# An expert layer's slots in halves of 128: pairs on full tiles, odd halves on half tiles beside them

### Which function is being tuned?

```python
xn = _layernorm(x, axis=-1)
s = einsum(scan(sigmoid(log_A), einsum(xn, B_w) + B_b), C_w) + C_b
logits = einsum('bsh,he->bse', xn, Wr) + br
routing_weights, expert_indices = top_k(logits, 2); routing_weights = softmax(routing_weights)
gate, up = einsum('bsh,ehi->besi', xn, W1), einsum('bsh,ehi->besi', xn, W3)     # H 256, I 512, E 8
y = einsum('besi,eih->besh', silu(gate) * up, W2)
out = x + s * silu(einsum('bse,besh->bsh', c, y))                                # c: weights of the two experts
```

### Which lines change?

Slots are rounded up to halves of 128 instead of 256. Two halves of one expert form a pair, and 64 pair tiles run as full tiles did. Up to seven halves are left over, one per expert; each runs as a half tile with weights of its own, one in the course of each group of eight pair tiles. A half tile has the tokens as the stationary operand and the weights as the moving one, so its hidden activations are transposed in between. It uses PSUM bank 6 alone. Its own weight buffers lie where x chunks 4 to 15 lay; these chunks are loaded a second time after the last half tile. GpSimd now works out a plan (which tile switches expert, which column of slots a tile reads, which expert a half tile has), the gathers copy their indices by it, and ScalarE issues the weight loads, with the expert number read from the plan. Loops are unrolled by eight tiles. Seven of the tiles before are gone.

```diff
-SLOT_TILES = EXP_TILES * TW // P
-SLOTS = SLOT_TILES * P
+PAIR_TILES = 2 * T // TW
+ODD_TILES = E - 1
+SLOT_TILES = 2 * PAIR_TILES + ODD_TILES + 1
+GROUP = 8
+assert PAIR_TILES == GROUP * (ODD_TILES + 1)
+SWITCH_AT, COLUMN_AT, PAIR_EXPERT_AT, ODD_EXPERT_AT, SWITCHES_AT, PLAN = 0, PAIR_TILES, 136, 145, 153, 154
+LOADED_AGAIN = range(4, 16)
...
+            for n in range(3):
+                if n == 2:
+                    eng.wait_ge(rows_zeroed, 16 * (ZERO_PARTS + 2))
+                load_w(eng, n, 0).then_inc(raw_loaded[n], 16)
+
+
+            eng.wait_ge(odd_stored, 16 * ODD_TILES)
+            for c in LOADED_AGAIN:
+                load_x(c)
...
-            tile_no = iota_f[:, 0:EXP_TILES]
-            link(eng.tensor_scalar(pool_t, tile_no, starts[:, 1:2], None, ALU.is_equal))
-            for e in range(2, E):
-                link(eng.tensor_scalar(pool_u, tile_no, starts[:, e:e + 1], float(e), ALU.is_equal, ALU.mult))
-                link(eng.tensor_tensor(pool_t, pool_t, pool_u, ALU.add))
-            eng.tensor_copy(new_expert[:, :], pool_t).then_inc(tiles_ready, 1)
+            eng.wait_ge(pairs_ready, 1)
+
+            def count(out, numbers, limits):
+
+                n = numbers.shape[1]
+                each = compared[:, 0:n * E].rearrange("p (n e) -> p n e", e=E)
+                link(eng.tensor_tensor(each, numbers.unsqueeze(2).broadcast_to([P, n, E]),
+                                       limits.unsqueeze(1).broadcast_to([P, n, E]), ALU.subtract))
+                link(eng.tensor_scalar(each, each, 0.0, 1.0, ALU.max, ALU.min))
+                link(eng.tensor_tensor(each[:, :, 0:4], each[:, :, 0:4], each[:, :, 4:8], ALU.add))
+                link(eng.tensor_tensor(each[:, :, 0:2], each[:, :, 0:2], each[:, :, 2:4], ALU.add))
...
+            far = 1000.0
+            link(eng.iota(plan_no, [[1, EXT + 1]], base=0, channel_multiplier=0, allow_small_or_imprecise_dtypes=True))
+            link(eng.tensor_scalar(odd_of, pairs, -2.0, None, ALU.mult))
+            link(eng.tensor_tensor(odd_of, odd_of, halves_of, ALU.add))
+            link(eng.tensor_scalar(odd_from, odd_of, -far, far, ALU.mult, ALU.add))
+            link(eng.tensor_tensor(odd_from, odd_from, pair_ends, ALU.add))
+            link(eng.memset(odd_from[:, E - 1:E], far))
+            count(odds_until, plan_no[:, 1:EXT + 1], odd_from)
+            columns = plan_f[:, COLUMN_AT:COLUMN_AT + PAIR_TILES]
+            link(eng.tensor_scalar(columns, plan_no[:, 0:PAIR_TILES], 2.0, None, ALU.mult))
+            link(eng.tensor_tensor(columns, columns, odds_until[:, 0:PAIR_TILES], ALU.add))
+
+            link(eng.tensor_tensor(pair_starts, pair_ends, pairs, ALU.subtract))
...
+            link(eng.memset(first_at[:, 0:1], far))
+            count(switches, plan_no[:, 0:PAIR_TILES + 1], first_at)
+            now, just_now = switches[:, 1:PAIR_TILES + 1], switches[:, 0:PAIR_TILES]
+            switched = plan_f[:, SWITCH_AT:SWITCH_AT + PAIR_TILES]
+            link(eng.tensor_tensor(switched, now, just_now, ALU.subtract))
...
+            link(eng.tensor_copy(plan_f[:, SWITCHES_AT:SWITCHES_AT + 1], switch_of[:, E - 1:E]))
+            for a, b in ((SWITCH_AT, COLUMN_AT + PAIR_TILES), (PAIR_EXPERT_AT, PAIR_EXPERT_AT + E + 1), (SWITCHES_AT, SWITCHES_AT + 1)):
+                eng.tensor_copy(plan[:, a:b], plan_f[:, a:b]).then_inc(plan_ready, 1)
...
             eng.tensor_tensor(token_step, token_step, trash, ALU.subtract).then_inc(token_step_ready, 1)
 
+            def odd_plan():
+
+                link(eng.memset(odds_before[:, 0:1], 0.0))
+                for e in range(1, E):
+                    link(eng.tensor_tensor(odds_before[:, e:e + 1], odds_before[:, e - 1:e], odd_of[:, e - 1:e], ALU.add))
...
+                link(eng.tensor_tensor(expert_of, odd_of, place, ALU.mult))
+                link(eng.memset(expert_of[:, E - 1:E], 0.0))
...
+                    eng.tensor_copy(plan[:, a:b], plan_f[:, a:b]).then_inc(odd_plan_ready, 1)
+
+            def tokens(i):
+                return [bass.IndirectOffsetOnAxis(ap=token_at[:, 2 * i + t:2 * i + t + 1], axis=0) for t in range(2)]
+
+            def odd_tokens(j):
+                return tokens(PAIR_TILES + j // 2)[j % 2]
+
             def gather(i):
-                for t in range(2):
-                    eng.indirect_dma_start(out=xg[:, i % XG_RING, t, :], out_offset=None, in_=xn_rows,
-                                           in_offset=bass.IndirectOffsetOnAxis(ap=token_idx[:, 2 * i + t:2 * i + t + 1], axis=0))\
+                column = planned(eng, COLUMN_AT + i, SLOT_TILES - 2)
+                link(eng.tensor_copy(token_at[:, 2 * i:2 * i + 2], token_idx[:, bass.ds(column, 2)]))
+                for t, rows in enumerate(tokens(i)):
+                    eng.indirect_dma_start(out=xg[:, i % XG_RING, t, :], out_offset=None, in_=xn_rows, in_offset=rows)\
                        .then_inc(xg_loaded[i % XG_RING], 16)
+
+            def odd_gather(j):
+                column, at = planned(eng, COLUMN_AT + PAIR_TILES + j, SLOT_TILES - 1), 2 * PAIR_TILES + j
+                link(eng.tensor_copy(token_at[:, at:at + 1], token_idx[:, bass.ds(column, 1)]))
+                eng.indirect_dma_start(out=odd_xg[:, :], out_offset=None, in_=xn_rows, in_offset=odd_tokens(j)).then_inc(odd_xg_loaded, 16)
+
...
+                if i % GROUP == 0 and i:
+                    eng.wait_ge(odd_stored, 16 * (i // GROUP))
+                elif i:
                     eng.wait_ge(y_stored[(i - 1) % Y_RING], 32 * ((i - 1) // Y_RING + 1))
-                for t in range(2):
-                    eng.indirect_dma_start(out=y_rows,
-                                           out_offset=bass.IndirectOffsetOnAxis(ap=token_idx[:, 2 * i + t:2 * i + t + 1], axis=0),
-                                           in_=y_sb[:, i % Y_RING, t, :], in_offset=None, bounds_check=T + TW - 1, oob_is_err=True,
-                                           compute_op=ALU.add)\
-                       .then_inc(y_stored[i % Y_RING], 16)
-
+                for t, rows in enumerate(tokens(i)):
+                    add_rows(rows, y_sb[:, i % Y_RING, t, :]).then_inc(y_stored[i % Y_RING], 16)
+
+            def odd_scatter(j):
+                last = GROUP * j + GROUP - 1
+                wait_apart(eng, odd_y_ready, j + 1)
+                eng.wait_ge(y_stored[last % Y_RING], 32 * (last // Y_RING + 1))
+                add_rows(odd_tokens(j), odd_y[:, :]).then_inc(odd_stored, 16)
...
+
+            def load_next(n, switch):
+
+                e = planned(eng, PAIR_EXPERT_AT + switch, E - 1)
+                wait_apart(eng, w_low[n], switch)
+                load_w(eng, n, e).then_inc(raw_loaded[n], 16)
+
+            def high_if(switch, n):
+
+                with eng.If(switch > 0):
+                    eng.wait_ge(raw_loaded[n], switch * 16 + 16)
                     high(n)
+                    for m in ((), (0, 1), (2,))[n]:
+                        load_next(m, switch + 1)
 
...
+            def odd_load(j):
+
+                wait_apart(eng, odd_plan_ready, 2)
+                if not isinstance(j, int) or j:
+                    wait_apart(eng, odd_w_low, 3 * j)
+                e = planned(eng, ODD_EXPERT_AT + j, E - 1)
+                for n in range(3):
+                    load_w(eng, n, e, odd_raw).then_inc(odd_raw_loaded, 16)
+
+            def odd_high(j, n):
+                eng.wait_ge(odd_raw_loaded, 48 * j + 48)
+                eng.activation(w_part(n, 0, odd_W), raw_part(n, odd_raw), ACT.Copy).then_inc(odd_w_high, 1)
+
+            def odd_piece(n, j):
+
+                if n == 4:
+                    eng.wait_ge(odd_xT_psum, j + 1)
+                    eng.activation(odd_xh[:, :], ps_odd[:, 0:KD * P], ACT.Copy).then_inc(odd_xh_ready, 1)
+                elif n in (5, 6):
+                    eng.wait_ge(odd_up_psum, 2 * j + (n - 4))
+                    eng.activation(odd_h[:, (n - 5) * D:(n - 4) * D], ps_odd[:, 0:D], ACT.Silu).then_inc(odd_silu_ready, 1)
+                elif n == 7:
+                    eng.wait_ge(odd_hT_psum, j + 1)
+                    eng.activation(odd_hh[:, :], ps_odd[:, :], ACT.Copy).then_inc(odd_hh_ready, 1)
+
+            def odd_keep_y_low(j):
+
+                eng.wait_ge(odd_weighed, j + 1)
+                eng.wait_ge(odd_done, j + 1)
...
+
+            def expert_step(i, n, y=True, gate=True, xT=True, odd=None, odd_ended=None):
+
+                r = n % 2
                 if y:
...
-                return eng.value_load(new_expert[0:1, bass.ds(i, 1)], min_val=0, max_val=E - 1)
-
-            def low_if(e, n):
-
...
+
+            odd_slot = slice(2 * PAIR_TILES, 2 * PAIR_TILES + 1)
+
+            def odd_low(j, n):
+                eng.wait_ge(odd_w_high, 3 * j + (n + 1))
+                eng.tensor_tensor(w_part(n, 1, odd_W), raw_part(n, odd_raw), w_part(n, 0, odd_W).bitcast(f32), ALU.subtract).then_inc(odd_w_low, 1)
+
+            def odd_piece(n, j):
+
+                if n == 4:
```

(189 more changed lines are left out.)

287 lines of the change are left out of this document (194 added, 93 removed).

### What does the profiler show before the change?

How to read it: one execution, slowest core, us unless ns; L and a number is a source line. 1 busy time by engine, 2 the same in 40 slices (tenths; PEclk the granted TensorE clock), 3 DMA queues, 4 the chain that set the end, 5 groups by cost and what they waited for, 6 DMA issues and landing times.

```text
span 829.0 us, 17062 instructions
## 1 busy us (share of the span) xinstructions
PE 798.3 (96%) x5609; PEld 716.9 (86%) x5609; DVE 508.3 (61%) x1081; ACT 372.2 (45%) x658; POOL 438.5 (53%) x345
## 2 busy tenths in 40 slices
PE   2999979999999999999999999999999999999997
PEld 1554449999999999999999999999999999998786
DVE  6878954565767666567656455456565655454586
ACT  3884143444545444445445444345454544443340
POOL 4632241665665765666665665665666666643100
PEclk9999999999999999999999999999999999999999
DMA  9989731333544433334434433334454343332895
GB/s 296 341 259 319 121 96 46 58 64 58 129 68 105 86 64 57 56 63 90 100 66 109 78 64 62 53 62 89 101 113 90 64 63 64 51 45 32 253 367 204
DMA packets 88206, 93.35 MB, mean 113 GB/s; under 512 B 15282, under 2 KB 79540, under 8 KB 88180
## 3 DMA queue, kind: packets, MB, share of 16 engines
q0 software_dynamic: 27264, 37.39, 27.6%
q1 hardware_dynamic: 51476, 55.32, 20.8%
q10 hardware_dynamic: 9440, 0.34, 1.0%
HBM read 48.66 MB, written 44.37 MB: 112 GB/s over the span
## 4 chain that ended last, share of the span: by engine, by line
PE 88%; DVE 8%; DMA 2%; issue 1%; ACT 1%; POOL 0%; POOLq 0%; DVEq 0%; SPq 0%
PE bank L1133 16%; PE bank L1132 16%; PE bank L1134 16%; PE bank L1162 16%; PE bank L1163 8%; PE bank L1206 5%; PE bank L1121 4%; PE bank L1034 3%; DVE xnT L797 2%; PE bank L998 2%; DVE stats L666 1%; PE bank L1010 1%; DVE xnT L809 1%; PE bank L1202 1%; DMA x_sb<-L_attn_x 1%
## 5 line engine op out<-in xcount | busy, mean ns | idle before, releaser
L424 POOL DMA_INDIRECT y_rows<-y_sb,token_idx x142 | 230.4, 1623 | 217.7 <-DVE y_sb L875 178.8
L1132 PE MATMUL bank<-xh,W_sb 128*128 128x256 f32 x1136 | 318.8, 281 | 3.1 <-DVE xl L852 3.1
L1133 PE MATMUL bank<-xh,W_sb 128*128 128x256 f32 x1136 | 319.3, 281 | 0.0
L1134 PE MATMUL bank<-xl,W_sb 128*128 128x256 f32 x1136 | 318.3, 280 | 0.0
L863 DVE TENSOR_TENSOR hbuf<-hbuf,bank 128x512 f32<-128x512 f32 x142 | 97.6, 687 | 216.8 <-PE bank L1134 216.8
L1132 PEld LDWEIGHTS bank<-xh,W_sb 128*128 128x128 f32 x1136 | 214.9, 189 | 6.7 <-issue 3.5
L1133 PEld LDWEIGHTS bank<-xh,W_sb 128*128 128x128 f32 x1136 | 214.6, 189 | 0.0
L1134 PEld LDWEIGHTS bank<-xl,W_sb 128*128 128x128 f32 x1136 | 213.7, 188 | 0.0
L1162 PE MATMUL bank<-W_sb,hh 128*128 128x512 f32 x568 | 209.4, 407 | 0.0
L415 POOL DMA_INDIRECT xg<-xn_rows,token_idx x142 | 165.6, 1166 | 67.4 <-issue 43.0
L1163 PE MATMUL bank<-W_sb,hl 128*128 128x256 f32 x568 | 159.6, 281 | 0.0
(11 more groups left out here) (157 smaller groups left out, 640.4 us busy)
## 6 DMA issues: line engine op xcount, KB each, us to landing
raw<-L_ffn_W SPq DMA_DIRECT2D x24, 512.0 KB, 4.0
x_sb<-L_attn_x SPq DMA_DIRECT2D x16, 512.0 KB, 6.8
xn_rows<-h_sb SPq DMA_DIRECT2D x16, 512.0 KB, 5.5
y_rows<-xnT SPq DMA_DIRECT2D x4, 2048.0 KB, 16.8
yy<-y_rows SPq DMA_DIRECT2D x16, 512.0 KB, 8.8
out<-x_sb SPq DMA_DIRECT2D x15, 512.0 KB, 7.5
xg<-xn_rows,token_idx POOLq DMA_INDIRECT x142, 3.0
y_rows<-y_sb,token_idx POOLq DMA_INDIRECT x142, 3.8
```

What stands on the lines that cost most here:

```text
L424: eng.indirect_dma_start(out=y_rows, out_offset=bass.IndirectOffsetOnAxis(ap=token_idx[:, 2 * i + t:2 * i + t + 1], axis=0), in_=y_sb[:, i ...
L1132: eng.matmul(part, high, x_h, start=k == 0, stop=False)
L1133: eng.matmul(part, low, x_h, start=False, stop=False)
L1134: last = eng.matmul(part, high, x_l, start=False, stop=k == KD - 1)
```

### How long did it take before?

| | before |
|---|---|
| median of 3 runs | 830.58 us |
| profiled execution, its own time | 830.82 us |
| span of the profile | 829.0 us |
| TensorE matmul busy | 798.3 us (96%) |
| TensorE weight load busy | 716.9 us (86%) |
| VectorE busy | 508.3 us (61%) |
| ScalarE busy | 372.2 us (45%) |
| GpSimd busy | 438.5 us (53%) |
| chain that ended last, by engine | PE 88%, DVE 8%, DMA 2% |
| granted TensorE clock, mean | 0.995 |

### What happened to the run time?

Run time went down by 1.7%.

The changed kernel took 816.43 us, the median of 4 runs (815.59 to 818.63), against 830.58 us. The ratio is 0.9831, with a 95% interval of 0.9809 to 0.9853, so it is 14 us faster. The profiled execution's span went from 829.0 to 813.8 us.

A forecast was written before the change was run, and what follows sets the result against it. The prediction took TensorE to bound the expert stage. From 830.6 us it took 28 for the tiles and added 4 for the start and 4 for ScalarE's waits and splits: 810.6 us, predicted as 811, range 803 to 822 us.

The forecast's parts named there:

- Seven full tiles out, seven half tiles in: -28 us: Expert stage, bound by TensorE: seven full tiles (62.3 us) leave, seven half tiles (34.3 us) come in, giving back 28 us.
- left for transposes: TensorE's full tile: about 0.45 us left for four transposes, after 5.6 us of matmuls and 2.8 us of down pairs.
- The plan on GpSimd: +4 us: Before the first gather: plan takes 30 to 38 us, ends about when needed; index copies and slower one-hots included, 4 us lost.
- the slower one-hots: VectorE's one-hots beside GpSimd's plan: slower, counted with the index copies in the start's loss of about 4 us.
- Waits of ScalarE for VectorE before each weight load: Expert stage: ScalarE waits for VectorE's low part, plus half tiles' splits; mostly hidden, half a microsecond per set, 4 us.
- The second load of x is free: End of the expert stage: the second load of x (6 MB) falls under the last seven tiles and costs nothing.
- The strongest way to slower: Each weight set, ScalarE held at semaphores, stops TensorE 2.5 us: 35 us, about 838 us; slower by over 0.2%: 0.05.

The follow-up runs named there:

- the run that removed the stalls described below: The changed kernel with the pair tiles' weight loads issued by SyncE and ScalarE's loop over groups of eight tiles fully unrolled, together; 809.30 us, ratio 0.9740.

### Why was the prediction right, and where it was off?

The forecast was 811 us, 803 to 822; the time was 816.4 us. The direction and the main term held, and two costs against it were too small.

*Seven full tiles out, seven half tiles in: -28 us.* Held, and it is the main cause of the measured outcome. TensorE sets the expert stage before and after. A full step takes 8.92 us, so 62.4 us left. A half tile lengthens its group of eight steps by 5.0 us (4.9 were forecast), so 35.0 came in: -27.4 us. The stage took 622.87 us before, so 595.5 us are due; it took 595.37 us in the run that removed the stalls described below. With all half tiles left out the kernel took 783.9 us, so they are worth 33 us by the time and 31 us by the length of the expert stage. That is less than 35.0, mainly because the kernel without them stalled longer at one switch of weights, and the granted clock fell to 0.55 over 5 us there. The working has one small slip: 48 matmuls at its 0.12 us are 5.8 us, and it has 5.6; the remainder "left for transposes" absorbed it.

*The plan on GpSimd: +4 us, because it might end later than the token table needs it, with slower one-hots and index copies beside.* Mis-sized, and the reason given first was not the one at work. The head before the second tile grew by 6.15 us. The plan took 29.1 us (30 to 38 were forecast), ended at 106.9 us and was never waited for by the table. But while it ran, VectorE's instructions took longer, the slower one-hots that the forecast named in passing, and the table came 6.7 us later than before the change. With the plan put off until the table was written, the table came at 112.7 us, against 119.1 us in the changed kernel and 112.4 before the change: 6.4 us of it are the two running side by side. The whole then took 835.1 us in a single run, as the gathers waited for the plan. So running both side by side is still the better way: the second tile's transposes came 6.15 us later than before the change, and 23.2 us with the plan put off. The Trainium skill, "SBUF — State Buffer", section "SBUF: two separate sides", describes a port pair that GpSimd and some of VectorE's instructions (those in a two-port mode or with two inputs in SBUF) take from each other as an exclusive lock, for a whole instruction. One row agrees: a VectorE instruction that takes 0.23 us with GpSimd idle took 1.03 us, until 0.08 us after the end of GpSimd's of 1.13 us. The next does not show a hold for a whole instruction: the cast behind it took 0.69 us instead of 0.23 and ended 1.3 us before GpSimd's did. That the two slow each other is shown, by GpSimd's plan too (29.1 instead of 22.5 us); that this lock is how they do it, no run here shows.

*Waits of ScalarE for VectorE before each weight load: 0.5 us for each of 14 sets, 4 us with rounding down.* Mis-sized, and the sum doesn't follow from its own figure: 14 times 0.5 are 7 us, and no row gives a reason for the 4. The stalls were 6.2 us, near the 7, but by luck, as they didn't come as half a microsecond per set. Each of the seven switches of the pair tiles' weights held ScalarE twice, for 2.4 us and then for 1.9 to 3.3 us, and most of these holds stalled TensorE by 0.2 us or less. With these loads issued by SyncE the stalls went and the kernel took 811.0 us, the half tiles' own seven sets still being loaded by ScalarE. What the forecast put at nothing is that such a wait stalls TensorE by more than that only with company, and which company:

- A late start after ScalarE's jump back. Its loop now has eight steps of code instead of two, and after a jump its first instruction comes late. After one switch that added 4.77 us to the 2.44, and the step was 3.0 us too long; another place, with a late start of 3.67 us between the two holds of a switch, cost 0.85 us. Where no weights were new, a late start of 3.2 to 3.5 us stalled nothing. With only ScalarE's loop unrolled the 4.77 became 0.56 us, the wait stayed, and both stalls went; in all the stage lost 4.1 us and the kernel took 810.1 us.
- The half tile's work on the same steps. One switch in the middle of a group cost 1.9 us. Unrolling left 1.8 us of it; with all half tiles left out, no step there was over 0.12 us too long.

The jump is not enough for the late start. With the pair tiles' loads issued by SyncE the loop was kept, with less code in it, and after each jump ScalarE's first instruction began when TensorE released it (0.89 us after the one before it at the switch that had 4.77). The Trainium skill, "Runtime: NRT & Kernel Launch", section "Instruction fetch mechanics", says that a taken branch to a target outside the two pages that an engine holds has to wait for a fetch. The traces agree so far: the delay needs both the jump and the longer body, and at the jumps without new weights, where the loads are skipped, only their code can have made it. The profile's instruction queue q14 moved 74 packets in the changed kernel, 60 with the loop unrolled and 39 with the shorter loop. Whether the fetch itself makes the delay, no run here shows.

*The second load of x is free.* Held: from the transposes of C to the end it is 75.7 us against 75.8, and the last seven steps are 8.9 us each.

*The strongest way to slower, TensorE stopped for 2.5 us at each of 14 weight sets.* ScalarE was indeed held for about that long twice at each of seven switches, but its slack against TensorE took nearly all of it.

The span is then 829.0 - 27.4 + 6.15 + 6.2 - 0.1 = 813.85 us, measured 813.8 us. The 6.15, the 6.2 and the 0.1 are differences of the two traces, so the sum closes by itself; what was counted apart from them is the 27.4, and the run without stalls bears it out. The profiled execution was the fastest of the four, 0.8 us below their median. The head's term isn't a fixed one: VectorE wrote the token table at 119.1 us in the changed kernel's profiled execution, at 118.6 with the loads on SyncE, at 116.7 with ScalarE's loop unrolled and at 117.1 with both, though neither edit touches VectorE or GpSimd up to there. So the delay against the 112.4 us before was 4.3 to 6.7 us, and why it varies stays open.

### What carries over to other kernels?

Where one engine is full for a whole stage, the gain of less padding can be counted from its instructions, here to 0.6 us in 27.4; the losses are elsewhere, where slack is used twice. Ask of each new wait what else is late in the same step (a jump back, more work for the same engine), since two delays that each hide can stall together. And ask of an edit that removes a wait what else it removes: moving the loads also shortened the loop. Work that moves to GpSimd "in the shadow" of VectorE isn't free even when it ends in time: it lengthens VectorE's instructions, and where VectorE is the limit, that is on the path.

### What did the runs show of the hardware?

- Beside GpSimd's plan, about 29 us of it, VectorE's table came 6.4 us later than with the plan put off, and the plan itself was 6.6 us longer than mostly alone. In other kernels with the same code up to there the table came 0.4 to 2.4 us earlier.
- After ScalarE's jump to the top of a loop with eight steps of code it had 4.77 and 4.57 us without work right after a switch of weights, and 3.2 to 3.5 us where no weights were new. Unrolled, 0.56 us stood at the first place; with the loop kept and the loads' code out of it, 0.89 us, ended by TensorE.
- Without the half tiles, TensorE idled for 3.75 us at one switch, after steady work at a granted clock of 1.00. The granted clock was 0.77 in the 5 us that hold most of the idle time and 0.55 in the next 5, between the levels of 1.2 and 2.4 GHz, and the step was 6.5 us too long in all. In the changed kernel it idled for 2.78 us at the same switch, and the granted clock stayed 1.00.
